# Shorter spacers between the last gathers and less filler on TensorE in a recommendation kernel

### What is the reference?

```python
x = relu(dense_features @ W0 + b0)            # 2048x13 -> 512
x = relu(x @ W1 + b1)                         # -> 256
dense_out = relu(x @ W2 + b2)                 # -> 64
emb = jax.vmap(lambda t, idx: t[idx], in_axes=(0, 1), out_axes=1)(tables, sparse_features)   # 2048x26x64
gram = jnp.einsum('bid,bjd->bij', emb, emb)
interact = gram[:, TRIU_I, TRIU_J]            # 325 pairs of the 26 fields
return concatenate([dense_out, interact], axis=1) @ Wt + bt    # -> 256
```

### What was edited?

The spacers of the last stage's six gathers (batches 7, 8 and 9) are 256 columns wide in place of 384. The filler in front of the transposition of batch 8 is taken out. The two fillers behind the transpositions of batches 8 and 9 have 384 and 256 columns in place of 512. `fill` now takes a number of columns in place of a number of matmuls; the other three fillers, all ahead of the last stage, stay at 512 columns.

```diff
+LAST_SPACER = 256
...
-    for step, at in [..., (("F", 1), ("G", 5, 0, QUADS)),
-                     (("F", 2), ("T", 6, 2))]:
+    for step, at in [..., (("F", 512), ("G", 5, 0, QUADS)),
+                     (("F", 512), ("T", 6, 2)), (("F", 512), ("T", 6, 2))]:
         steps.insert(steps.index(at) + 1, step)
...
-    steps += [("T", n, 0), ("G", n - 1, 0, QUADS), ("F", 1), ("T", n + 1, 0), ("F", 1), ("G", n, 0, QUADS),
-              ("T", n + 2, 0), ("F", 1), ("G", n + 1, 0, QUADS), ("W", group, 0, LAST_T), ("W", group, LAST_T, TILES)]
+    steps += [("T", n, 0), ("G", n - 1, 0, QUADS), ("T", n + 1, 0), ("F", 384), ("G", n, 0, QUADS),
+              ("T", n + 2, 0), ("F", 256), ("G", n + 1, 0, QUADS), ("W", group, 0, LAST_T), ("W", group, LAST_T, TILES)]
...
                         if b > 0:
-                            nc.gpsimd.memset(spacer[:, U * r + u, :], 0.0)
+                            nc.gpsimd.memset(spacer[:, U * r + u, 0:SPACER if b < LAST else LAST_SPACER], 0.0)
...
-            def fill(n):
-                for _ in range(n):
-                    nc.tensor.matmul(out_ps[1][:, :], ident[:, :], mlp[:, 0:512], start=True, stop=True)
+            def fill(columns):
+                nc.tensor.matmul(out_ps[1][:, 0:columns], ident[:, :], mlp[:, 0:columns], start=True, stop=True)
```

More of the change, by code:

```diff
@@ L126, in pe_steps @@
     half = TILES // 2 + 1
-    for step, at in [(("W", 0, 0, half), ("T", 5, 2)), (("W", 0, half, TILES), ("T", 6, 0)), (("F", 1), ("G", 5, 0, QUADS)),
-                     (("F", 2), ("T", 6, 2))]:
+    for step, at in [(("W", 0, 0, half), ("T", 5, 2)), (("W", 0, half, TILES), ("T", 6, 0)), (("F", 512), ("G", 5, 0, QUADS)),
+                     (("F", 512), ("T", 6, 2)), (("F", 512), ("T", 6, 2))]:
         steps.insert(steps.index(at) + 1, step)
     n, group = LAST, len(TOPS) - 1
-    steps += [("T", n, 0), ("G", n - 1, 0, QUADS), ("F", 1), ("T", n + 1, 0), ("F", 1), ("G", n, 0, QUADS),
-              ("T", n + 2, 0), ("F", 1), ("G", n + 1, 0, QUADS), ("W", group, 0, LAST_T), ("W", group, LAST_T, TILES)]
+    steps += [("T", n, 0), ("G", n - 1, 0, QUADS), ("T", n + 1, 0), ("F", 384), ("G", n, 0, QUADS),
+              ("T", n + 2, 0), ("F", 256), ("G", n + 1, 0, QUADS), ("W", group, 0, LAST_T), ("W", group, LAST_T, TILES)]
     return steps
```

### What does the profiler show before the change?

The page is one execution under the profiler, slowest core; times in us unless marked ns, Lnnn a source line. Parts: engine busy times, 40 slices in busy tenths (PEclk is TensorE's granted clock), DMA queues, the critical chain, the costliest instruction groups (busy, mean ns, idle before and its releaser), DMA issues.

```text
span 92.6 us, 833 instructions; the slowest of 8 cores (91.9 to 92.6 us)
## 1 busy us (share of the span) xinstructions
PE 49.8 (54%) x182; PEld 35.3 (38%) x182; DVE 42.7 (46%) x105; ACT 22.5 (24%) x88; POOL 70.0 (76%) x104
## 2 busy tenths in 40 slices
PE   0059199531651193129311941108997795976980
PEld 0046188220630190019001900007684731643960
DVE  3366930019339406910592002990198037576721
ACT  0003800320043007000700061000350087257410
POOL 2357779898988889898989898989898989870000
PEclk9999999999755555555795555555569999999999
DMA  0989411010101010101010101010101210100001
GB/s 7 111 241 249 158 54 28 14 28 14 28 14 28 14 28 18 28 14 28 14 32 14 28 18 28 14 28 21 28 14 28 71 28 14 28 14 14 0 0 57
DMA packets 2590, 3.71 MB, mean 40 GB/s; under 512 B 1085, under 2 KB 1469, under 8 KB 2586
## 3 DMA queue, kind: packets, MB, share of 16 engines
q0 software_dynamic: 1696, 1.74, 9.9%
q1 hardware_dynamic: 602, 1.27, 4.9%
q10 hardware_dynamic: 288, 0.66, 3.7%
HBM read 3.41 MB, written 0.26 MB: 40 GB/s over the span
## 4 chain that ended last, share of the span: by engine, by line
POOL 61%; issue 12%; DMA 11%; PE 10%; POOLq 1%; DVE 1%; DVEq 0%
POOL emb L340 44%; POOL spacer L339 17%; DMA emb<-tables,row_idx 8%; PE out_ps L482 3%; DMA idx_sb<-idx 3%; PE gram_ps L455 3%; PE rowsT_ps L438 2%; POOLq L190 1%; PE gram_ps L463 1%; PE out_ps L489 1%; DVE out_sb L384 0%; DVE row_idx L362 0%; DVE table_no L357 0%; DVE clamped L359 0%; POOL spacer L331 0%
## 5 line engine op out<-in xcount | busy, mean ns | idle before, releaser
L340 POOL DMA_INDIRECT emb<-tables,row_idx x52 | 49.4, 950 | 9.7 <-issue 9.4
L303 ACT COPY feat<-gram_ps 32x48 f32<-32x48 f32 (+2 forms) x80 | 18.4, 229 | 50.9 <-PE gram_ps L455 47.3
L438 PE MATMUL rowsT_ps<-ident_sb,emb 128*128 128x128 f32 x26 | 8.9, 369 | 30.5 <-DMA emb<-tables,row_idx 29.4
L286 DVE COPY wideT<-rowsT_ps 64x384 f32<-64x384 f32 x14 | 11.3, 805 | 21.1 <-PE rowsT_ps L438 20.9
L339 POOL MEMSET spacer<- 128x384 f32 x44 | 19.2, 435 | 0.0
L438 PEld LDWEIGHTS rowsT_ps<-ident_sb,emb 128*128 128x128 f32 x26 | 4.2, 162 | 38.2 <-issue 38.2
L455 PE MATMUL gram_ps<-wideT,embT 128*128 128x200 f32 x56 | 17.6, 482 | 0.9 <-DVE embT L287 0.9
L303 DVE COPY feat<-gram_ps 32x48 f32<-32x48 f32 (+2 forms) x64 | 14.4, 225 | 2.8 <-PE gram_ps L463 1.0
L455 PEld LDWEIGHTS gram_ps<-wideT,embT 128*128 128x128 f32 x56 | 14.7, 280 | 1.6 <-issue 1.4
L267 DVE COPY embT<-rowsT_ps 128x128 f32<-128x128 f32 x2 | 0.7, 374 | 16.2 <-PE rowsT_ps L438 16.2
L287 DVE COPY embT<-rowsT_ps 128x384 f32<-128x384 f32 (+2 forms) x10 | 7.2, 725 | 1.6 <-PE rowsT_ps L438 1.5
(11 more groups left out here) (23 smaller groups left out, 14.3 us busy)
## 6 DMA issues: line engine op xcount, KB each, us to landing
w_top_sb<-w_top SPq DMA_DIRECT2D x1, 896.0 KB, 10.4
emb<-tables,row_idx POOLq DMA_INDIRECT x52, 2.5
mlp_sb<-mlp ACTq DMA_DIRECT2D x1, 579.5 KB, 6.7
out<-out_sb SPq DMA_DIRECT2D x2, 128.0 KB, 1.8
ident_sb<-ident ACTq DMA_DIRECT2D x1, 64.0 KB, 3.0
idx_sb<-idx SPq DMA_DIRECT2D x1, 52.0 KB, 2.8
xw_sb<-xw SPq DMA_DIRECT2D x1, 39.0 KB
unread<-tables,first_row POOLq DMA_INDIRECT x1, 9.8
```

The source lines that it names most:

```text
L286: copy(wideT[half, u, st, :, f0:f0 + nf].rearrange("p s x -> p x s"), turned[half, :, :])
L303: last = copy(dst[FP * g:FP * (g + 1), t:t1, :, :, s], gram[FP * s:FP * (s + 1), :, :, src:src + QUAD * (t1 - t - 1) + 1:QUAD].rearrange(" ...
L340: nc.gpsimd.indirect_dma_start(emb[:, r, u, :], None, tables_d[:, :], bass.IndirectOffsetOnAxis(ap=row_idx[:, U * r + u:U * r + u + 1], ax ...
L438: last = nc.tensor.transpose(rowsT_ps[b % 2][:, i * P:(i + 1) * P], emb[:, r, :, :].rearrange("p u e -> p (u e)"), ident[:, :])
```

### What were the times without the change?

| what | value |
|---|---|
| time, median of 3 runs | 94.25 us (94.24 to 94.38) |
| the profiled execution's own time | 94.16 us |
| its span on the slowest core | 92.6 us |
| GpSimd busy | 70.0 us (76%) |
| TensorE matmuls busy | 49.8 us (54%) |
| share of the chain that ended last: gathers L340, spacers L339 | 44%, 17% |
| granted TensorE clock, mean of the slowest core | 0.779 |
| granted clock from 66 to 68 us, 70 to 90 us | 0.50, 1.00 |

### What did the forecast say?

GpSimd's spacers and gathers were taken to bound the last stage. Spacers 0.8 us plus last filler 0.2 to 0.3, minus 0.05 to 0.1 for VectorE's copies, gave about 0.95 us: 94.25 to 93.3 us, range 93.0 to 93.9.

### Faster or slower?

Run time went up by 2.2%.

The changed kernel takes 96.46 us (median; four executions of 96.09, 96.23, 96.69 and 96.71) against 94.25 us before (94.09 to 94.38): a ratio of 1.0223, with a 95% interval of 1.0176 to 1.0270. The cores that are long, and have a low mean clock, are different ones in each execution.

The account below looks back on a forecast made before the run.

Parts of the forecast that it names:

- the strongest way to the other side: TensorE, idling more from 78 to 85 us, drops its clock to 0.5: about 96.5 us; held unlikely, 0.09 for slower.
- an idle stretch of 1.18 us: TensorE's wait before 72.28 us, which left the clock at 1.00; taken as a sign against a fall.
- The price that the prediction put on the fall: At half clock the top layer's 3.23 us would double, and the kernel would take about 96.5 us.
- The spacers: Before the last stage's gathers, six spacers shrink by 0.13 us each; the last gather lands 0.8 us earlier.
- The last filler: Ahead of the last products, halved, it ends before the copy they need and gives back 0.2 to 0.3 us.
- The filler taken out: Ahead of the second transposition, 1.02 us mostly inside a wait for the gather; removing it alone frees nothing.

### Why was the prediction wrong?

The main cause of the slower kernel: the two shortened fillers let TensorE's granted clock fall from 1.00 to 0.50 near the end, on three of eight cores in the profiled execution. On the slowest core it stood at 0.50 from about 83.6 to 90.5 us; the top layer took 4.95 us in place of 3.23 and the last products 1.85 us where a core that kept the clock took 1.08. From the landing of the last gather to the end of the top layer it took 8.2 us (83.74 to 91.97) against 5.5 before (84.47 to 90.00): 2.7 us lost, 0.7 us gained by the earlier gather, 2.0 us net, about what the span grew by (92.6 to 94.5 us). With the shorter spacers and both later fillers back at 512 columns the kernel took 93.69 us, a ratio of 0.9930 (0.9906 to 0.9954) to the kernel before, and no core lost its clock in the profiled execution; with the filler cuts and the old spacers it took 97.36 us against 94.43 us for the kernel before. Over all runs, 21 of the 22 executions in which one or both of these fillers were shorter took 94.99 us or more, and one of the 38 in which both had 512 columns (95.51 us).

**The step that failed** is the chance given to that fall. The forecast of 93.3 us had no term for it. The prediction named it as the strongest way to the other side, but held it unlikely, since an idle stretch of 1.18 us some ten microseconds earlier had left the clock at 1.00. One idle stretch was the wrong thing to look at. With the filler ahead of the second transposition of the last stage put back, no idle stretch from there on was over 0.69 us on a core that fell, and the kernel took 96.64 us. With that filler left out and the two later ones long, TensorE sat idle for up to 0.99 us in front of that transposition, and all eight cores kept the clock. Summed up, the waits and the fillers point the wrong way as well: on two such cores the waits of 0.3 us and more around the last stage's transpositions and products came to 1.31 us where the clock fell and to 1.46 us where it held, and the fillers to 2.43 and 2.04 us. What the runs show is which fillers count. With the filler ahead of the second transposition out, the one behind it, cut from 1.02 to 0.81 us with the last left long, gave executions of 93.53, 96.35, 97.83 and 98.20 us; the last filler alone cut, from 1.02 to 0.60 us, gave six from 94.99 to 97.08 us.

The price that the prediction put on the fall, about 96.5 us, came close to the measured 96.46 us partly by luck. It doubled the top layer alone, which is 3.23 us more. On the slowest core the top layer took 1.72 us more, as the clock was back before it ended, and the products, which the price left out, took 0.77 us more (1.85 against 1.08). A smaller loss than priced met a smaller gain than forecast.

The Trainium skill, in "TensorE: Matmul & The Clock Gate", section "Part 1: The HAM clock gate (the "warmup" mystery)", says that the clock is gated by how busy the array has been recently and has two levels, 1.2 and 2.4 GHz. The traces agree on the levels: whole stretches stand at 0.50 or 1.00, with values between only where it switches. The Trainium skill, on the same page, section "A second HAM failure mode: psum-queue depth-cycling", tells of a kernel whose frequent short idle times between groups of matmuls made the clock go back and forth. The trace is in line with it: with waits of 0.3 to 1.1 us between its groups, the slowest core went from 1.00 to 0.50 near 83.6 us and back near 90.5 us.

**The spacers** were right in kind and oversized. One shrank from 0.43 to 0.33 us, by 0.10 and not by the estimated 0.13, which is 0.6 us for six instead of 0.8. Alone they brought the kernel to 93.88 us, a ratio of 0.9937 (0.9901 to 0.9972).

**The last filler** was to give 0.2 to 0.3 us by ending ahead of VectorE's copy, and gave almost nothing. The term that was missed is the 0.25 us from the end of that copy to the first product. TensorE's rows (start us, us) before, and on a core of the changed kernel that kept its clock:

```profile
84.59 0.30 PE L438 MATMUL rowsT_ps<-ident_sb,emb 128*128 128x128 f32 x1 [0.74 <-DMA emb<-tables,row_idx]
84.73 1.02 PE L489 MATMUL out_ps<-mlp_sb,ident_sb 128*128 128x512 f32 x2
85.69 1.08 PE L463 MATMUL gram_ps<-embT 64*128 64x32 f32 x16
```

```profile
83.95 0.30 PE L439 MATMUL rowsT_ps<-ident_sb,emb 128*128 128x128 f32 x1 [0.61 <-DMA emb<-tables,row_idx]
84.09 0.60 PE L489 MATMUL out_ps<-mlp_sb,ident_sb 128*128 128x256 f32 x2
84.99 1.08 PE L464 MATMUL gram_ps<-embT 64*128 64x32 f32 x16 [0.31 <-DVE embT L288]
```

From the transposition to the products it was 1.10 us before (84.59 to 85.69) and 1.04 us in the changed kernel (83.95 to 84.99). The full filler had been hiding nearly all of the copy and of this delay. There was 0.06 us to win, and the filler that was cut for it held the clock.

**The filler taken out** ahead of the second transposition was said to free nothing by itself, as it ran mostly inside a wait for a gather. That held: without it and with the later ones long the kernel took 93.69 us, against 93.88 us with all three, and the two intervals overlap.

What stays open is where the limit lies, what in the last microseconds decides, and why it does not strike every core. In one execution of the changed kernel a core that fell and one that did not had the same instructions, and TensorE had been busy for 1.24 and 1.16 of the two microseconds from 82 to 84 us; the three falls of that execution came near 83.6, 85.9 and 86.4 us, so the moment is not tied to one step of the program. Neither of the later fillers was shortened with the one ahead of the second transposition in its place and the other long.

### What carries over to other kernels?

Before a filler is shortened, ask what it buys: hold its end against the end of the copy that the next matmul needs plus the delay from that copy to the matmul (0.25 us here), and if as little is left as here (0.06 us), leave it. A filler may do its work several microseconds later, in the clock of a long matmul chain that ends the kernel, and since the slowest of eight cores sets the time, a fall on any one of them costs the whole kernel; so look at every core, not at the median one. When waits in front of TensorE are shortened and fillers are cut in one change, time them apart: here the first alone gave 0.6 per cent (93.88 against 94.43 us) and the second alone took 3 (97.36 us).

### What did the runs show of the hardware that was not expected?

- With a filler of 1.02 us already left out, 0.21 us less of the next one (1.02 to 0.81 us) gave three of four executions up to 4.7 us longer than the fourth (96.35 to 98.20 against 93.53 us). In the one of 96.35 us the trace shows the clock lost on one core; in the two others one core and two cores were long (96.0 to 96.6 us), with mean clocks of 0.73 to 0.75. Leaving out the first filler alone had cost nothing (93.69 us).
- The clock can fall while TensorE is working. With the filler ahead of the second transposition out and the last one cut, it fell near 86.2 to 86.4 us on three cores, inside a top layer that had been running there since 85.7 to 85.9 us. On one of them the last wait had ended at 84.76 us, 1.4 us before the fall. On the slowest the 14 instructions took 4.92 us in place of 3.23.
- A zero fill by GpSimd of 256 columns on 128 partitions took 0.33 us and one of 384 columns 0.43 us, so a third of the columns took away less than a quarter of the time.
